# Cross attention in two layers on one core: the loop over batches written out, the context's split staged ahead, the division fed from PSUM

**Trace summary.** One profiled execution on the slowest core, in us unless ns is written; L12 is line 12 of the kernel. 1 busy time (PEld: TensorE's weight loads), 2 busy tenths in 40 slices (PEclk: granted clock), 3 DMA queues, 4 the chain that ended last, 5 costly groups with the idle time before them and its releaser, 6 DMA issues.

```text
span 1909.8 us, 47718 instructions
## 1 busy us (share of the span) xinstructions
PE 1609.6 (84%) x17920; PEld 1183.1 (62%) x17920; DVE 956.6 (50%) x2368; ACT 573.4 (30%) x1158; POOL 679.3 (36%) x662
## 2 busy tenths in 40 slices
PE   7887978789787897878978789787897879988877
PEld 4675756557565565655656566665665656666555
DVE  3356245753357533675235842367423673256564
ACT  3133213332233222342223422233222332233222
POOL 1143223542244422453224522255222552244444
PEclk9898989899897998979989899897998979999888
DMA  7715022422324223242232422224222342212110
GB/s 280 244 61 204 28 87 79 177 106 99 116 95 159 92 90 129 108 139 100 82 131 111 162 93 99 95 112 159 96 92 94 114 157 97 69 50 66 58 55 21
DMA packets 96171, 210.20 MB, mean 110 GB/s; under 512 B 10060, under 2 KB 58572, under 8 KB 95340
## 3 DMA queue, kind: packets, MB, share of 16 engines
q1 hardware_dynamic: 95932, 206.94, 30.6%
HBM read 153.96 MB, written 76.57 MB: 121 GB/s over the span
## 4 chain that ended last, share of the span: by engine, by line
PE 61%; DVE 17%; issue 12%; ACT 5%; SPq 1%; DMA 1%; DVEq 1%; POOL 1%; ACTq 0%; POOLq 0%
PE job_ps L713 15%; PE job_ps L724 14%; PE sc_ps L795 14%; DVE max_ps L1054 11%; PE max_ps L749 6%; PE pv_ps L820 4%; PE job_ps L847 3%; PE job_ps L835 3%; ACT key_hi L944 3%; ACT probs L1006 2%; DVE chunk_max L1054 2%; PE job_ps L866 2%; DVE xt_lo L1039 1%; SPq L470 1%; PE job_ps L756 1%
## 5 line engine op out<-in xcount | busy, mean ns | idle before, releaser
L1054 DVE CUSTOM_DVE_ANT_0 max_ps<-max_ps,bias_row 112x500 f32<-112x500 f32 x768 | 506.5, 700 | 270.8 <-PE max_ps L749 262.9
L1286 POOL TENSOR_TENSOR acc<-acc,probs 125x448 f32<-125x448 f32 x384 | 441.8, 1177 | 326.8 <-ACT probs L1006 326.5
L1006 ACT ACTIVATE probs<-sc_ps 125x448 f32<-125x448 f32 x768 | 379.4, 542 | 483.5 <-PE sc_ps L795 306.0
L1286 POOL TENSOR_TENSOR acc<-probs 125x448 f32<-125x448 f32 x128 | 148.0, 1178 | 771.3 <-ACT probs L1006 771.3
L1032 DVE SCALAR_TENSOR_TENSOR key_lo<-job_ps,cols,key_hi 128x500 fp32r<-128x500 f32 x96 | 70.8, 738 | 374.0 <-ACT key_hi L944 374.0
L795 PE MATMUL sc_ps<-max_rows,max_keys 64*125 64x224 f32 x1536 | 218.9, 293 | 35.7 <-issue 24.6
L820 PE MATMUL pv_ps<-probs,vals 125*32 125x112 f32 x6144 | 241.4, 278 | 0.6 <-ACT probs L1006 0.6
L820 PEld LDWEIGHTS pv_ps<-probs,vals 125*32 125x32 f32 x6144 | 149.1, 115 | 51.9 <-issue 26.0
L713 PE MATMUL job_ps<-xt_hi,wk_hi 128*128 128x500 f32 x384 | 170.4, 444 | 3.3 <-DVE xt_lo L1039 3.3
L724 PE MATMUL job_ps<-wv_hi,xt_hi 128*125 128x512 f32 x384 | 160.8, 419 | 11.0 <-ACT vals L959 8.8
L795 PEld LDWEIGHTS sc_ps<-max_rows,max_keys 64*125 64x125 f32 x1536 | 151.4, 200 | 28.4 <-issue 21.9
(11 more groups left out here) (93 smaller groups left out, 2435.8 us busy)
## 6 DMA issues: line engine op xcount, KB each, us to landing
context_hi<-xt_hi SPq DMA_DIRECT2D x32, 750.0 KB, 4.9
context_lo<-xt_lo SPq DMA_DIRECT2D x32, 750.0 KB, 6.2
vals<-in_ctx_dram SPq DMA_DIRECT2D x32, 750.0 KB
context_turned<-in_ctxT_dram SPq DMA_DIRECT2D x7, 3000.0 KB, 12.7
mem_hi<-context_hi SPq DMA_DIRECT2D x28, 750.0 KB, 7.5
xt_lo<-context_turned SPq DMA_DIRECT2D x28, 750.0 KB, 6.6
mem_lo<-context_lo SPq DMA_DIRECT2D x27, 750.0 KB, 5.1
wo<-in_Wo0T_dram SPq DMA_DIRECT2D x8, 1024.0 KB, 5.6
```

The lines of the kernel that those rows point to most:

```text
L1006: nc.scalar.activation(tile_of(n).rearrange("p j c -> p (j c)"), sc_ps[n % SC][0:TP, 0:W], ACT.Exp).then_inc(s_exp, 1)
L1054: nc.vector.tensor_tensor_reduce(out=bank, in0=bank, in1=bias_row[:, layer, c * CW:(c + 1) * CW], scale=1.0, scalar=FLOOR, op0=ALU.add, op ...
L1286: nc.gpsimd.tensor_tensor(acc[0:TP, h, :], first, probs[0:TP, n % RING * W:(n % RING + 1) * W], ALU.add).then_inc(s_acc, 1)
```

**Timings so far.**

- time, median of 3: 1904.98 us (1902.73 to 1910.52)
- profiled execution's own time: 1911.6 us
- its span: 1909.8 us
- TensorE matmuls busy: 1609.6 us (84%)
- VectorE busy: 956.6 us (50%)
- ScalarE busy: 573.4 us (30%)
- GpSimd busy: 679.3 us (36%)
- mean granted clock of TensorE: 0.915
- `context_lo` store, issue to landing (median): 6.2 us
- `xt_lo` load, issue to landing (median): 6.6 us

**Reference program.**

```python
Q = (x @ Wq.T + bq)                       # layer 0; per batch 56 x 512
K = (ctx @ Wk.T + bk); V = (ctx @ Wv.T + bv)    # 1500 x 512
attn = softmax(where(mask, Q K^T / sqrt(16), -inf))
x1 = layernorm(x + (attn @ V) @ Wo.T + bo) * ln_g + ln_b
z = layernorm(x1) * gamma + beta          # layer 1
out = x1 + softmax(where(mask1, (z @ Wq1.T) ctx^T / 4, -inf)) @ ctx @ Wout.T
```

**Modification.** The loop is written out: the same units are emitted for every batch with constant waits, and the counters that only the loop needed are gone. The context of a batch is no longer split in place in the units that have no projections; it is loaded in halves of a row block into the free half of the key tiles, split there by ScalarE and VectorE (`stage`) in the units with value projections a batch earlier, stored to DRAM, and read back as high and low part (`load_split`). `numer` goes to the job bank of the sum in PSUM; the division is one token and reads PSUM; `max_rows` is set by one operation. The key projections are spread over more units, every group has at most one round of maxima as a rule, on VectorE a round goes ahead of a key's low half that stands just before it, and TensorE waits for each of the two maxima banks by itself. The lines of `sem_inc` on `s_passed` are removed. The diff, cut to its core:

```diff
...
+def plain(out=()):
+    return [["spread", "max", "sum", "R"], ["weigh", "R"], ["weigh", "R"], ["weigh", "R"] + list(out), ["weigh", "R"], ["weigh", "R"]]
+
+
-         [[["spread", "max", K(3, 1)], ["sum", "weigh", "R", K(4, 1), "R"], ["weigh", "R", "div0", K(5, 1), "R"], ["weigh", "R", "div1"], ["weigh", "R", "div2"], ["weigh"]],
-          [["spread", "max", K(6, 1), "R"], ["sum", "weigh", "R", K(7, 1), "R"], ["weigh", "R", "div0", K(8, 1), "R"], ["weigh", "R", "div1"], ["weigh", "div2"], ["weigh"]],
-          [["spread", "max", K(9, 1), "R"], ["sum", "weigh", "R", K(10, 1), "R"], ["weigh", "R", "div0", K(11, 1), "R"], ["weigh", "R", "div1"], ["weigh", "div2"], ["weigh"]],
-          [["spread", "max", "R"], ["R", "sum", "weigh"], ["R", "weigh", "div0"] + SPLIT, ["R", "weigh", "div1"] + SPLIT, ["R", "weigh", "div2"] + SPLIT, ["R", "weigh"] + SPLIT],
-          [["spread", "max", "R"] + SPLIT, ["R", "sum", "weigh"] + SPLIT, ["R", "weigh", "div0"] + SPLIT, ["R", "weigh", "div1"] + SPLIT, ["R", "weigh", "div2"] + SPLIT, ["R", "weigh"] + SPLIT],
-          [["spread", "max", "R"] + SPLIT, ["R", "sum", "weigh"] + SPLIT, ["R", "weigh", "div0"] + SPLIT, ["R", "weigh", "div1"] + SPLIT, ["R", "weigh", "div2", "q0"] + SPLIT, ["R", "weigh"] + SPLIT],
-          [["spread", K(0, 2), "max"], ["sum", "weigh", "R", K(1, 2), "R"], ["weigh", "R"] + DIV + [K(2, 2), "R"], ["weigh", "R", V(0, 2)], ["weigh", "R", ("out", 0, 1), V(1, 2)],
-           ["weigh", "ln", V(2, 2), V(3, 2)]],
-          [[V(4, 2), "max", "z", V(5, 2)], ["sum", "weigh", "Q1", V(6, 2)], ["weigh", "spread"] + DIV + [V(7, 2), "R"], ["weigh", "R", V(8, 2), "R"], ["weigh", "R", V(9, 2), "R"],
-           ["weigh", "R", ("out", 1, 0), V(10, 2), V(11, 2)]]],
+         [[["spread", "max", K(3, 1), "sum", "R"], ["weigh", K(4, 1), "R"], ["weigh", K(5, 1), "R"], ["weigh", "R"], ["weigh", "R"], ["weigh", "R", K(6, 1)]],
+          [["spread", "max", "sum", "R"], ["weigh", "R"], ["weigh", K(7, 1), "R"], ["weigh", "R"], ["weigh", "R"], ["weigh", "R", K(8, 1)]],
+          [["spread", "max", "sum", "R"], ["weigh", "R"], ["weigh", K(9, 1), "R"], ["weigh", "R"], ["weigh", "R"], ["weigh", "R", K(10, 1)]],
+          [["spread", "max", "sum", "R"], ["weigh", "R"], ["weigh", K(11, 1), "R"], ["weigh", "R"], ["weigh", "R"], ["weigh", "R"]],
+          plain(), [["spread", "max", "sum", "R"], ["weigh", "R"], ["weigh", "R"], ["weigh", "R", "q0"], ["weigh", "R"], ["weigh", "R"]],
+          [["spread", K(0, 2), "max", "sum", "R"], ["weigh", K(1, 2), "R", "stage"], ["weigh", K(2, 2), "R", "stage"], ["weigh", "R", ("out", 0, 1), V(0, 2), "stage"],
+           ["weigh", "R", "ln", V(1, 2), "stage"], ["weigh", "R", V(2, 2), V(3, 2), "z", "stage"]],
+          [[V(4, 2), "max", "sum", "Q1", "stage"], ["weigh", "spread", V(5, 2), "R", "stage"], ["weigh", V(6, 2), "R", "stage"], ["weigh", V(7, 2), "R"],
+           ["weigh", V(8, 2), "R", V(9, 2)], ["weigh", ("out", 1, 0), "R", V(10, 2), "R", V(11, 2)]]],
+STAGES = 2 * KT
+SH = T // 2
...
+        def staged(at):
+
+            return 2 if at[0] == PRO else at[1] + 3 if at[0] == LOOP and at[1] + 3 < B else None
+
+        def stage_part(s):
+            t = slice(s % 2 * SH, (s % 2 + 1) * SH)
+            return key_hi[:, 1, t], key_lo[:, 1, t]
 
...
-            def load_xt(at, db):
+            def load_xt(at):
+
+                for k in range(KT):
+                    sp.dma_start(xt_lo[:, k, :].bitcast(F32), ctx_dram[1, k * P:(k + 1) * P, :]).then_inc(s_xt[k], 16)
+
+            def load_split(at, db):
 
                 sp.wait_ge(s_job, banks.done(at, K(L0_KEYS - 1, db - 1)))
-                sp.wait_ge(s_kept, of_batch(at, db, KEPT, 0))
-                sp.wait_ge(s_ctx, of_batch(at, db, 16, 0))
-                sp.sem_inc(s_passed, 1)
+                sp.wait_ge(s_kept, KEPT[at[1] + db])
                 for k in range(KT):
-                    sp.dma_start(xt_lo[:, k, :].bitcast(F32), ctx_dram[at[1] + db, k * P:(k + 1) * P, :]).then_inc(s_xt[k], 16)
+                    sp.dma_start(xt_hi[:, k, :].bitcast(F32), hi_dram[at[1] + db, k * P:(k + 1) * P, :]).then_inc(s_xt[k], 16)
+                    sp.dma_start(xt_lo[:, k, :].bitcast(F32), lo_dram[at[1] + db, k * P:(k + 1) * P, :]).then_inc(s_xt[k], 16)
+
+            def stage_load(at, s):
+
+                b = staged(at)
+                if s >= 2:
+                    sp.wait_ge(s_kept, KEPT[b - 1] + 32 * (s - 1))
+                k, h = divmod(s, 2)
+                sp.dma_start(stage_part(s)[1].bitcast(F32), ctx_dram[b, k * P:(k + 1) * P, h * SH:(h + 1) * SH]).then_inc(s_stage_in[h], 16)
+
+            def stage_store(at, s):
+
+                b = staged(at)
+                sp.wait_ge(s_stage_lo, (b - 2) * STAGES + s + 1)
+                k, h = divmod(s, 2)
+                for dst, src in zip((hi_dram, lo_dram), stage_part(s)):
+                    sp.dma_start(dst[b, k * P:(k + 1) * P, h * SH:(h + 1) * SH], src.bitcast(F32)).then_inc(s_kept, 16)
+
+            def stage(at, s):
+
+                if staged(at):
+                    stage_store(at, s)
+                    if s + 2 < STAGES:
+                        stage_load(at, s + 2)
...
-                    if n == 0:
+                    if n == 0 and at[0] == PRO:
 
                         pe.wait_ge(s_split_lo, of_batch(at, db, SPLITS, (k + 1) * PARTS))
+                    elif n == 0:
+                        pe.wait_ge(s_xt[k], 16 + 32 * (at[1] + db - 1))
...
-                if not (at[0] == PRO and n == 0):
-                    pe.wait_ge(s_red, upto(at, N_MAX, n))
                 for h in range(RG):
+                    if not (at[0] == PRO and n == 0):
+                        pe.wait_ge(s_red, upto(at, N_MAX, n + h - 1))
...
-            with pe.Fori(0, TURNS) as i:
+            for i in range(TURNS):
...
+            def stage_hi(at, s):
+                n = (staged(at) - 2) * STAGES + s
+                act.wait_ge(s_stage_in[s % 2], (n // 2 + 1) * 16)
+                hi, lo = stage_part(s)
+                nc.scalar.activation(hi, lo.bitcast(F32), ACT.Copy).then_inc(s_stage_hi, 1)
+
             def copy_numer(at, k):
+
+                key = ("sum", k)
                 act.wait_ge(s_pv, upto(at, G, (k + 1) * G))
-                if not (at[0] == PRO and k == 0):
-                    act.wait_ge(s_attn, upto(at, 1, k))
-                nc.scalar.activation(numer[:, :], pv_ps[:, 0:PW], ACT.Copy).then_inc(s_numer, 1)
+                act.wait_ge(s_job, banks.done(at, key))
+                nc.scalar.activation(job_ps[banks.slot(at, key)][:, NUMER], pv_ps[:, 0:PW], ACT.Copy).then_inc(s_numer, 1)
...
-                nc.vector.tensor_scalar(max_rows[:, 0, :], bank, pair_of[:, 0:1], None, ALU.mult).then_inc(s_rows_set, 1)
-                nc.vector.tensor_scalar(max_rows[:, 1, :], bank, pair_of[:, 1:2], None, ALU.mult).then_inc(s_free_dve, 1)
-
-            def invert(at, k):
-
-                if not (at[0] == PRO and k == 0):
-                    dve.wait_ge(s_attn, upto(at, 1, k))
-                dve.wait_ge(s_job, banks.done(at, ("sum", k)))
-                nc.vector.reciprocal(recip[:, :], job_ps[banks.slot(at, ("sum", k))][:, 0:PW]).then_inc(s_free_dve, 1)
-
-            def divide(at, k, step, part):
+                nc.vector.tensor_tensor(max_rows[:, :, :], bank.unsqueeze(1).to_broadcast(shape),
+                                        pair_of[:, :].unsqueeze(2).to_broadcast(shape), ALU.mult).then_inc(s_free_dve, 1)
+
+            def divide(at, k, step):
 
                 layer, ct, _ = attributes(at[0], k)
-                if part == 0:
-                    dve.wait_ge(s_free_dve, banks.freed(at, ("sum", k)))
-                    dve.wait_ge(s_numer, upto(at, 1, k + 1))
-                    step.inc(nc.vector.tensor_tensor(recip[:, :], numer[:, :], recip[:, :], ALU.mult))
-                if part == 1:
-                    step.wait()
-
-                    step.inc(nc.vector.tensor_scalar(half0[:, :], recip[:, 0:S], hsel[:, 0:1], cols[:, 2, ct:ct + 1] if layer == 0 else 0.0,
-                                                     ALU.mult, ALU.add))
-                if part == 2:
-                    step.wait()
-                    nc.vector.scalar_tensor_tensor(out=attn[layer][:, ct, :], in0=recip[:, S:2 * S], scalar=hsel[:, 1:2], in1=half0[:, :],
-                                                   op0=ALU.mult, op1=ALU.add).then_inc(s_attn, 1)
+                bank = job_ps[banks.slot(at, ("sum", k))]
+                dve.wait_ge(s_numer, upto(at, 1, k + 1))
+                dve.wait_ge(s_free_dve, banks.freed(at, ("sum", k)) - 1)
+                step.inc(nc.vector.reciprocal(recip[:, :], bank[:, SUMS]))
+                step.wait()
+                step.inc(nc.vector.tensor_tensor(bank[:, RATIO], bank[:, NUMER], recip[:, :], ALU.mult))
+                step.wait()
+
+                ratio = bank[:, RATIO]
```

(182 more changed lines are left out.)

39 lines of the change are left out of this document (removed).

**Outcome.** The edit saved 5.1% of the run time.

The kernel after takes 1811.26 us (median of four, 1803.82 to 1815.37) against 1907.75 us before: 0.9492 of the time, 95% interval 0.9452 to 0.9532, about 96 us less. The profiled executions have spans of 1813.2 and 1909.8 us.

A forecast was written before the change was run, and what follows sets the result against it. TensorE, busy 1609.6 of 1909.8 us, was taken to carry the kernel. 28 us times six turns is 168, the ends give some 22 more; 1905 less 190 is about 1715 us, range 1640 to 1800.

The forecast's parts named there:

- The staged context costs DMA time only: Reading the split context back from DRAM was said to cost only DMA time, which has room; no us counted.
- way to slower: ScalarE waits for each staged half before its exponentials: 307 us uncovered, two thirds enough for near 1925 us; slower 0.06.
- First unit of a turn: First unit of a loop turn, 35.9 us, falls to about 26 without jump and with earlier maxima: 10 us.
- Three short units: Three units a turn without projections, one read at 21.6 us, fall to 17.5 as splits leave: 12 us a turn.
- Other units: Remaining units of a turn: finer waits for the two maxima banks and earlier maxima win 6 us.
- Division and earlier maxima: Undivided division delays first maxima, counted in the short units' 17.5 us; earlier maxima counted in first and remaining units.
- Both ends: The straight parts before and after the loop were to give some 22 us more.

**Why the prediction was wrong.**

The main cause of the gain is the loop written out: done alone on the kernel before, it took the time from 1906.6 to 1843.5 us, 63 of the 96 us. The rest of the change is worth some 79 us more (1764.3 us with one split moved, against 1843.5), but as made it gave 47 us of that back, because ScalarE waited in five of the six turns for the last of the eight halves in which a batch's context is staged. Moving that one split two groups later brought 1764.3 us; having SyncE take up the sixth half ahead of two other loads brought 1766.8 us.

The prediction was 1715 us (1640 to 1800); the direction was right, the forecast gain of 190 us was twice what came.

- *The staged context costs DMA time only; the sum has no term for it.* This step failed. The staging also puts ScalarE behind a chain of store, load and split, and behind everything that SyncE has in its queue. ScalarE stood 13.1, 7.9, 12.4, 8.5 and 12.3 us ahead of the eighth half in five turns, 54 us, and the last unit of a turn grew from 46.8 to 57.0 us; in the last turn, which stages nothing, it took 47.7. The prediction named this as its way to slower, at 307 us if nothing were covered, and gave it little chance. Seven of the eight halves were nearly always covered; the eighth was not, as the store that its load waits for stood behind a weight load whose issue took 6 to 8 us.
- *First unit of a turn: 10 us, by the missing jump and the earlier maxima.* Measured 34.3 to 24.3 us, mean of the six turns, with one key projection more in it. Most of it is the jump: with the loop alone written out it is 25.2. The size is in part luck: the prediction took 35.9 us for all six turns, but the first is entered without a jump and took 27.3, while the other five fell by 11.7 us each.
- *Three short units: 12 us a turn, down to 17.5 us each, as the splits leave.* This term was too large. Measured 62.0 to 55.1 us, 7 us, with one more key projection in them. The 12 us come out if each of the three takes 21.6 us, as the one that was read did; the first took 18.6, and 17.5 us each would have been 9.5 us a turn. With each split cut to two columns VectorE lost 4.7 us a turn and the kernel took 14 us less, 2.3 us a turn; how the 7 us divide between splits, division and token order was not shown.
- *Other units: 6 us a turn.* With the eighth half two groups later, units 1, 2, 6 and 7 of a turn (counted from 0) take 129.7 us instead of 138.2, so this term was on the low side.
- *Division and earlier maxima.* The prediction gave the division no price of its own. Putting it back in SBUF cost 33 us, undoing VectorE's order cost 24 us, both measured with the eighth half later. The two make up 57 of the 79 us; the rest was not taken apart.
- *Both ends: 22 us.* They gave 3.6. The prologue won 7 us (260.0 to 253.1), but the last unit of the seventh batch went from 33.8 to 40.7 us: its layer norm (`ln`) was moved into it from the end of the unit before, and TensorE stands 7.9 us waiting for the norm. The loop alone written out, with the old order, had this unit at 37.6 us, so the norm is not all of it.

Of the 94 us that were missing, the last unit's wait is about 55 by the traces (the turns took 218.9 us, 209.8 with the eighth half later), the ends are 18, and the turns' other terms together 20 (24.6 us a turn in place of 28).

**What to carry to other kernels.**

A transfer that is late need not be a matter of bandwidth alone: ask what stands ahead of its issue in the issuing queue, and what stands behind its consumer in the consuming engine's queue. Give each staged piece a place at which a whole round of store, load and the queue's other work has passed; moving the last of eight pieces was worth half as much as the whole change. Price the jump of a hardware loop by comparing the turn that is entered without one with the others, and take that as the least: here it gave 8.4 us in the first unit, where straight code saved 11.1 in it and 63 us in all.

**What the runs showed of the hardware.**

The jump back costs more than its own instruction. In the kernel before, TensorE stood 3.21 and 4.48 us around one jump with no wait that the profile shows, and its granted clock was 0.50, the lower level of 1.2 GHz, from 1198 to 1206 us; in the five turns entered by a jump the first unit took 35.7 us, 11.1 us more than in straight code (24.6). The Trainium skill, "Advanced Engine Details and Errata", section Control Flow Timing, gives about 108 ns for a compare-and-branch. By that figure the branch itself is about a hundredth of the 11.1 us, an estimate; no run here times it alone. In the 12 us behind the last matmul ahead of each of the five jumps, a queue that the profile calls instruction (q14) carried four packets of 8 KB; with the loop written out it carried one or none in the same places. Whether TensorE stood for them was not shown.

A VectorE operation with two SBUF operands can cost four times its own length while GpSimd works. In the run with the division in SBUF the sum took 277 ns in the 14 cases without an overlapping GpSimd operation and 1166 ns in the 50 with one; from PSUM it took 276 ns either way. The multiply, which reads two operands from SBUF as well, took 275 ns: none of its 64 cases met a GpSimd operation. The split of 375 columns in the kernel before took 545 and 1136 ns in the same two cases, and one of two columns 157 and 931 ns. The Trainium skill, "SBUF — State Buffer", section Who interferes with whom, says that an instruction of VectorE with two SBUF inputs contends with one of GpSimd that reads SBUF; these numbers agree. Fewer, longer operations lost less here, though in other units of a turn: 8 of 750 columns took 8.7 us a batch, 16 of 375 took 15.0.
